# Four graph layers on eight cores: loads split over two queues, a padding mask per graph, and a new static order on every engine

## The diff under test

The first constants are split in two, so that the layer 0 weights come alone; ACT issues the first features, the rest of the early constants and the features of graph 3, and SP the other loads in a new order, with the 697 KB of other constants behind the adjacency of all four graphs. The padding mask gets a place per graph, in the buffer of the transposed adjacency, whose load now waits until `edges1` has read the mask. The lists of PE, ACT, POOL and DVE are written anew. The four `bias_rel` steps of layer 3 stand early in PE's list and hold banks D, F, G and H from there to the end of layer 3; the steps between, from there to the last graph's turn in layer 3, use A, B, C and E. ACT's copies of the second layer's weights stand behind layer 0's first graph. DVE does `finish1(0)` ahead of `shift(1, 0, 1)`. The steps themselves are otherwise the same, but for waits.

```diff
-        pad = sb("pad", [P, NT, N])
+        pad = adjT_sb
...
             def load_adjT(g):
+                sp.wait_ge(sem("l1_edge"), g + 1)
                 sp.dma_start(adjT_sb[g][:], adjT[g]).then_inc(sem(f"adjT_loaded_{g}"), 16)
 
-            sp.dma_start(cst[:, 0:EARLY], consts[:, 0:EARLY]).then_inc(sem("early_consts"), 16)
-            load_xT(0)
+            sp.dma_start(cst[:, 0:FIRST], consts[:, 0:FIRST]).then_inc(sem("w0_loaded"), 16)
             load_adj(0)
             load_xT(1)
-            load_x0(0)
-            sp.dma_start(cst[:, EARLY:SPLIT], consts[:, EARLY:SPLIT]).then_inc(sem("consts"), 16)
             load_adj(1)
             load_xT(2)
-            load_xT(3)
             load_adj(2)
+            load_x0(0)
+            load_adj(3)
+            sp.dma_start(cst[:, EARLY:SPLIT], consts[:, EARLY:SPLIT]).then_inc(sem("consts"), 16)
             load_x0(1)
-            load_adj(3)
...
PE
-            pe.wait_ge(sem("early_consts"), 16)
             spread(0, 1, 0, name="A"); spread(0, 0, 0, name="B"); project(0, 0, name="C"); project(0, 1, name="D")
-            project(0, 2, name="A"); project(0, 3, name="C"); spread(0, 0, 1, name="D"); spread(0, 1, 1, name="A")
...
+            spread(0, 0, 1, name="D"); spread(0, 1, 1, name="A"); project(0, 2, name="C"); spread(0, 1, 2, name="C")
...
+            turn_scores(0, 1, 0, name="H"); aggregate(0, 0, name="H"); turn_scores(0, 0, 1, name="G")
+            turn_scores(0, 1, 1, name="F"); bias_rel(0, name="D"); back01(0, 0, name="H"); bias_rel(1, name="G")
+            bias_rel(2, name="F"); turn_scores(0, 3, 1, name="H"); bias_rel(3, name="H")
...
ACT
-            copy_weights(0); copy_weights(1); split_bias(); copy_he(0, 0); copy_he(0, 1); copy_he(0, 2)
...
+            act.dma_start(xT_sb[0][:], xT[0]).then_inc(sem("xT_loaded_0"), 16)
+            act.dma_start(cst[:, FIRST:EARLY], consts[:, FIRST:EARLY]).then_inc(sem("ident_loaded"), 16)
+            act.dma_start(xT_sb[3][:], xT[3]).then_inc(sem("xT_loaded_3"), 16)
+            copy_weights(0); copy_he(0, 0); copy_he(0, 1); copy_he(0, 2); leaky(0, 1, 0); copy_he(0, 3)
...
POOL
-                gp.tensor_tensor(edge1[g][:], edge1[g][:], pad[:], ALU.add).then_inc(sem("l1_edge"), 1)
+                gp.tensor_tensor(edge1[g][:], edge1[g][:], pad[g][:], ALU.add).then_inc(sem("l1_edge"), 1)
...
DVE
-                if g:
-                    dve.wait_ge(sem("l1_edge"), g)
-                dve.tensor_scalar(pad[:], adj_sb[g][:], EPS, NEG, ALU.is_le, ALU.mult).then_inc(sem("l0_edge"), 1)
+                dve.tensor_scalar(pad[g][:], adj_sb[g][:], EPS, NEG, ALU.is_le, ALU.mult).then_inc(sem("l0_edge"), 1)
...
-            dve.wait_ge(sem("early_consts"), 16)
-            extend0(); edges0(0); maxima(0, 1, 0); maxima(0, 0, 0); offsets(0, 0); edges0(1); maxima(0, 0, 1)
...
-            shift(1, 0, 0); maxima(1, 0, 1); offsets(1, 1); finish0(2); shift(1, 1, 1); shift(1, 0, 1); finish1(0)
...
+            dve.wait_ge(sem("w0_loaded"), 16)
+            extend0(); edges0(0); maxima(0, 1, 0); maxima(0, 0, 0); edges0(1); offsets(0, 0); maxima(0, 1, 1)
...
+            shift(0, 0, 3); offsets(1, 1); finish0(2); shift(1, 1, 1); finish1(0); shift(1, 0, 1); finish0(3)
...
```

More of the change, by code:

```diff
@@ L40 @@
     WIDTH += _n
+FIRST = OFFSET["ident"][0]
 EARLY = OFFSET["w1"][0]
@@ L249, in spread @@
                 else:
+                    pe.wait_ge(sem("ident_loaded"), 16)
                     pe.wait_ge(sem(f"l{a}_he"), g + 1)
@@ L467, in _ @@
                 pe.matmul(bank_of["H"][:, 0:P], ones[:], ones[:], start=True, stop=True)
-            pe.wait_ge(sem("early_consts"), 16)
             spread(0, 1, 0, name="A"); spread(0, 0, 0, name="B"); project(0, 0, name="C"); project(0, 1, name="D")
-            project(0, 2, name="A"); project(0, 3, name="C"); spread(0, 0, 1, name="D"); spread(0, 1, 1, name="A")
-            spread(0, 0, 2, name="C"); spread(0, 0, 3, name="B"); spread(0, 1, 2, name="E")
-            spread(0, 1, 3, name="F"); turn_scores(0, 0, 0, name="D"); turn_scores(0, 1, 0, name="G")
@@ new lines, in _ @@
+            spread(0, 0, 2, name="B"); project(0, 3, name="E"); spread(0, 1, 3, name="E"); spread(0, 0, 3, name="A")
+            turn_scores(0, 2, 0, name="D"); turn_scores(0, 3, 0, name="F"); turn_scores(0, 0, 0, name="G")
+            turn_scores(0, 1, 0, name="H"); aggregate(0, 0, name="H"); turn_scores(0, 0, 1, name="G")
+            turn_scores(0, 1, 1, name="F"); bias_rel(0, name="D"); back01(0, 0, name="H"); bias_rel(1, name="G")
+            bias_rel(2, name="F"); turn_scores(0, 3, 1, name="H"); bias_rel(3, name="H")
@@ new lines, in _ @@
+            turn_scores(0, 2, 1, name="B"); turn_x1(0, name="A"); aggregate(0, 1, name="B"); project(1, 0, name="C")
+            back01(0, 1, name="B"); spread(1, 0, 0, name="C"); spread(1, 1, 0, name="E")
+            turn_scores(0, 0, 2, name="E"); turn_scores(0, 1, 2, name="B"); turn_x1(1, name="C")
+            project(1, 1, name="C"); turn_scores(0, 3, 2, name="E"); turn_scores(0, 2, 2, name="B")
+            spread(1, 1, 1, name="C"); spread(1, 0, 1, name="A"); turn_scores(0, 2, 3, name="E")
@@ new lines, in _ @@
+            turn_scores(0, 3, 3, name="C"); turn_scores(1, 3, 0, name="C"); aggregate(0, 2, name="B")
+            turn_scores(1, 0, 0, name="C"); turn_scores(1, 1, 0, name="E"); turn_scores(1, 2, 0, name="A")
+            back01(0, 2, name="B"); turn_scores(0, 1, 3, name="E"); aggregate(1, 0, name="A")
+            turn_scores(0, 0, 3, name="C"); back01(1, 0, name="A"); aggregate(0, 3, name="C")
+            turn_scores(1, 3, 1, name="E"); turn_scores(1, 2, 1, name="B"); turn_x1(2, name="C")
+            back01(0, 3, name="E"); project(1, 2, name="C"); turn_scores(1, 1, 1, name="B")
@@ new lines, in _ @@
+            turn_scores(1, 0, 1, name="A"); spread(1, 0, 2, name="C"); turn_x2(0, name="B"); aggregate(1, 1, name="A")
+            conv1(0, name="C"); turn_x1(3, name="B"); places(0, name="E"); back01(1, 1, name="A")
+            taps_high(0, 4, 0, name="C"); project(1, 3, name="B"); taps_high(4, 8, 0); distances(0, name="E")
+            spread(1, 1, 2, name="A"); spread(1, 1, 3, name="B"); taps_high(8, 13, 0); turn_x2(1, name="E")
+            taps_high(13, 17, 0); conv1(1, name="A"); taps_low(0, 9, 0); message(0, name="E")
@@ new lines, in _ @@
+            taps_high(0, 4, 1, name="A"); spread(1, 0, 3, name="E"); taps_high(4, 8, 1); places(1, name="B")
+            taps_high(8, 13, 1); message(1, name="E"); taps_high(13, 17, 1); taps_low(9, 17, 0)
+            turn_scores(1, 2, 2, name="B"); taps_low(0, 9, 1); distances(1, name="C"); taps_low(9, 17, 1)
+            turn_scores(1, 1, 2, name="E"); turn_scores(1, 3, 2, name="B"); turn_scores(1, 0, 2, name="A")
+            turn_scores(1, 1, 3, name="C"); turn_scores(1, 0, 3, name="E"); state_new(0, name="B")
@@ new lines, in _ @@
+            aggregate(1, 2, name="A"); turn_scores(1, 3, 3, name="E"); turn_scores(1, 2, 3, name="B")
+            state_new(1, name="C"); back01(1, 2, name="A"); gather(0, name="E"); aggregate(1, 3, name="C")
+            gather(1, name="B"); back01(1, 3, name="C"); gate_early(1, 0, name="E"); gate_early(0, 0, name="B")
+            gate_high(1, 0); gate_high(0, 0); gate_low(1, 0); gate_low(0, 0); gate_early(0, 1, name="A")
+            turn_x2(2, name="E"); gate_high(0, 1); gate_early(2, 0, name="B"); gate_low(0, 1); conv1(2, name="C")
@@ new lines, in _ @@
+            gate_high(2, 0); gate_low(2, 0); gate_early(2, 1, name="A"); state_new(2, name="E"); gate_high(2, 1)
+            gate_low(2, 1); message(2, name="B"); taps_high(0, 4, 2, name="C"); places(2, name="A")
+            taps_high(4, 8, 2); turn_x2(3, name="B"); taps_high(8, 13, 2); distances(2, name="A")
+            gate_early(1, 1, name="E"); message(3, name="B"); gate_high(1, 1); conv1(3, name="A"); gate_low(1, 1)
+            taps_high(13, 17, 2); gather(2, name="B"); places(3, name="A"); taps_low(0, 9, 2); state_new(3, name="E")
@@ new lines, in _ @@
+            taps_low(9, 17, 2); distances(3, name="A"); gate_early(1, 2, name="C"); gate_early(0, 2, name="E")
+            gate_high(1, 2); gate_high(0, 2); gate_low(1, 2); gate_low(0, 2); back2(0, name="A"); back2(1, name="B")
+            gate_early(2, 2, name="C"); taps_high(0, 4, 3, name="E"); gate_high(2, 2); taps_high(4, 8, 3)
+            gate_low(2, 2); taps_high(8, 13, 3); taps_high(13, 17, 3); gather(3, name="A"); taps_low(0, 9, 3)
+            back2(2, name="B"); taps_low(9, 17, 3); gate_early(0, 3, name="A"); gate_early(2, 3, name="C")
@@ new lines, in _ @@
+            gate_early(1, 3, name="E"); gate_high(0, 3); gate_high(2, 3); gate_low(0, 3); gate_low(2, 3)
+            gate_high(1, 3); gate_low(1, 3); turn_h(0, name="A"); turn_h(1, name="B"); turn_h(2, name="E")
+            convolve_root(0); relate(0, name="A"); convolve_root(1); back2(3, t=0, name="B"); relate(1, name="C")
```

(77 more changed lines are left out.)

16 lines of the change are left out of this document (removed).

## The computation

```python
def gat0(x, adj, W, a):            # 4 heads of 32 features
    h = heads(x @ W)
    e = e_i[:, :, :, None] + e_j[:, :, None, :]
    e = where(e > 0, e, 0.2 * e)
    e = where(adj > 0, e, -9e15)
    return softmax(e) @ h
def gat1(x, adj, Wp, w, bias):
    s = leaky(s_left + s_right + adj * we, 0.2) + -9e15 * (adj <= 1e-5)
    return leaky(x + softmax(s) @ h + bias, 0.5)
def conv_gru(x, ...):              # adjacency is not used here, mask = the graph
    xconv = relu(bn(conv17(relu(bn(conv1(x))))) + x)
    xnmp  = (exp(-dist(x @ wse)) * mask) @ relu(x @ wmsg + bmsg)
    return gru([xconv, xnmp], x)
def graph_conv(x, adj, ...):
    h = layernorm(x) * gamma + beta
    return x + relu(adj @ h @ Wrel + brel + h @ Wroot)

for layer in (gat0, gat1, conv_gru, graph_conv):
    x = layernorm(x + layer(x, ...))
```

## Where the time went without the edit

| what | value |
|---|---|
| time, median of 3 runs | 154.31 us (lowest 154.07, highest 164.24) |
| span of the profiled execution, slowest core | 152.8 us (cores 151.6 to 152.8) |
| PE busy | 120.7 us (79%) |
| PE weight loads | 104.6 us (68%) |
| DVE busy | 122.0 us (80%) |
| ACT busy | 97.5 us (64%) |
| POOL busy | 48.2 us (32%) |
| DVE line 896 (`shift`) | 32.5 us in 64 instructions, mean 575 ns |

### One profiled run, no edit

One profiled execution on the slowest core, in us unless ns is written; L12 is line 12 of the kernel. 1 busy time (PEld: TensorE's weight loads), 2 busy tenths in 40 slices (PEclk: granted clock), 3 DMA queues, 4 the chain that ended last, 5 costly groups with the idle time before them and its releaser, 6 DMA issues.

```text
span 152.8 us, 3056 instructions; the slowest of 8 cores (151.6 to 152.8 us)
## 1 busy us (share of the span) xinstructions
PE 120.7 (79%) x1008; PEld 104.6 (68%) x1008; DVE 122.0 (80%) x442; ACT 97.5 (64%) x223; POOL 48.2 (32%) x95
## 2 busy tenths in 40 slices
PE   7815946005798659859899999999999999999960
PEld 7615934005457347538579998899979999998950
DVE  1196899999999999999997779881569994567993
ACT  4004929942738989698599998825883568128361
POOL 7608835898092210023242000001001700020542
PEclk9995699965559999999999999999999999999997
DMA  4799971000000000000000000000000000000012
GB/s 122 167 287 355 298 263 38 2 0 0 2 0 0 0 6 0 0 4 0 0 4 0 2 0 0 4 0 0 4 2 0 4 0 0 2 0 4 0 43 94
DMA packets 3471, 6.54 MB, mean 43 GB/s; under 512 B 384, under 2 KB 2048, under 8 KB 3328
## 3 DMA queue, kind: packets, MB, share of 16 engines
q1 hardware_dynamic: 3456, 6.35, 14.0%
HBM read 5.83 MB, written 0.52 MB: 42 GB/s over the span
## 4 chain that ended last, share of the span: by engine, by line
PE 49%; DVE 31%; DMA 6%; issue 4%; ACT 4%; SPq 2%; POOL 2%; POOLq 0%; DVEq 0%
DVE area L896 13%; DVE area L868 7%; DMA xT<-in_xT 6%; PE bank_E L346 4%; PE bank_E L352 3%; PE bank_E L347 3%; ACT area L528 2%; PE bank_A L352 2%; PE bank_A L347 2%; PE bank_A L346 2%; PE bank_D L347 2%; PE bank_D L346 2%; PE bank_D L352 2%; PE bank_C L284 1%; PE bank_B L284 1%
## 5 line engine op out<-in xcount | busy, mean ns | idle before, releaser
L770 POOL TENSOR_TENSOR stat<-stat,mhalf 128x2 f32<-128x2 f32 (+2 forms) x18 | 13.7, 761 | 84.8 <-DVE stat L842 65.6
L896 DVE SCALAR_TENSOR_TENSOR area<-area,small 128x256 f32<-128x256 f32 x64 | 32.5, 575 | 2.4 <-ACT area L528 2.4
L528 ACT ACTIVATE area<-area,small 128x256 f32<-128x256 f32 x64 | 26.8, 498 | 1.0 <-DVE small L885 1.0
L551 ACT ACTIVATE x<-area,stat 128x128 f32<-128x128 f32 x16 | 7.0, 487 | 6.3 <-POOL stat L773 6.2
L720 POOL TENSOR_TENSOR w_lo<-w_raw,w_hi 128x256 fp32r<-128x256 f32 x13 | 10.2, 827 | 1.5 <-ACT w_hi L658 1.5
L269 PE MATMUL bank_C<-cst,area 128*128 128x128 f32 x12 | 2.8, 376 | 9.5 <-DVE area L896 9.5
L346 PE MATMUL bank_E<-h_hi,w_lo 128*128 128x256 f32 x34 | 8.8, 294 | 0.3 <-ACT h_hi L590 0.3
L269 PEld LDWEIGHTS bank_C<-cst,area 128*128 128x128 f32 x12 | 1.9, 192 | 10.0 <-DVE area L896 9.9
L347 PE MATMUL bank_E<-h_hi,w_hi 128*128 128x256 f32 x34 | 8.4, 281 | 0.0
L535 ACT ACTIVATE area<-bank_A 128x512 f32<-128x512 f32 x8 | 4.8, 595 | 4.1 <-PE bank_A L269 4.0
L346 PEld LDWEIGHTS bank_E<-h_hi,w_lo 128*128 128x128 f32 x34 | 6.4, 189 | 0.7 <-issue 0.7
(11 more groups left out here) (485 smaller groups left out, 422.1 us busy)
## 6 DMA issues: line engine op xcount, KB each, us to landing
w_raw<-in_consts SPq DMA_DIRECT2D x1, 1664.0 KB, 13.9
adj<-in_adj SPq DMA_DIRECT2D x4, 256.0 KB, 8.6
adjT<-in_adjT SPq DMA_DIRECT2D x4, 256.0 KB, 13.7
cst<-in_consts SPq DMA_DIRECT2D x1, 697.0 KB, 8.7
xT<-in_xT SPq DMA_DIRECT2D x4, 128.0 KB, 7.4
x<-in_x SPq DMA_DIRECT2D x4, 128.0 KB, 7.9
out<-area SPq DMA_DIRECT2D x3, 128.0 KB, 1.9
cst<-in_consts SPq DMA_DIRECT2D x1, 256.0 KB, 2.8
```

The costliest lines, as they stand in the source:

```text
L528: last = act.activation(low[g][:, hp, t, h, :], sc[g][:, hp, t, h, :], ACT.Identity, bias=small[a][g][:, 3, at:at + 1], scale=SLOPE)
L551: last = act.activation(dst[:, t, :], src[:, t, :], ACT.Identity, bias=stat[k][g][:, 11 * NT + t:11 * NT + t + 1], scale=stat[k][g][:, 10 ...
L770: last = gp.tensor_tensor(rstd, var, mhalf[:, 0:kinds * n].rearrange("p (k t) -> p k t", k=kinds), ALU.pow)
L896: last = dve.scalar_tensor_tensor(sc[g][:, hp, t, h, :], sc[g][:, hp, t, h, :], small[a][g][:, 2, at:at + 1], low[g][:, hp, t, h, :], ALU. ...
```

## A guess before measuring

DVE was taken to bound the kernel to about 75 us, then PE to 148; 2.2 + 0.5 + 0.5 + 1.2 = 4.4 us, less 0.5 for bank waits, leaves 3.9 us won and 150.4 us, range 147.0 to 154.4.

## Timing with the edit

The edit cost 1.3% of the run time.

The changed kernel takes 156.31 us (median of 4 runs, 156.01 to 156.55) against 154.35 us of the kernel before in the same rounds: a ratio of 1.0131, with a 95% interval of 1.0115 to 1.0147. It is 1.3% slower, where 150.4 us had been forecast. Ratios leave out single executions in a slower state of the chip, such as the 164.24 us of the kernel before. The profiled execution has a span of 154.5 us on the slowest core (152.6 to 154.5) against 152.8.

The account below looks back on a forecast made before the run.

Parts of the forecast that it names:

- Time is therefore won by letting DVE start earlier: First half, up to about 75 us: DVE was taken as the bound (16.65 of 17 us busy), so starting it earlier saves time.
- The head start: At the start of DVE's work: 2.2 us from two waits that should go, 0.5 us from the first adjacency's wait.
- `finish1(0)` ahead of one `shift`: DVE, end of layer 1 of the first graph: four instructions, 1.7 us, only moved, so counted as 0.5 us won.
- The bias steps: PE's full half: four steps of 0.31 us leave it for a stretch where PE has gaps, 1.2 us won.
- Four banks: PE's full half: turning over four banks instead of eight makes claims wait for ACT or DVE reads, 0.5 us lost.
- a rival of 6 us: PE's full half: about 60 bank claims wait 0.1 us more each, kernel takes 156.4 us; no separate chance given.

## Review

### Why the prediction was wrong

The forecast was 150.4 us, 3.9 us faster; the kernel became 1.96 us slower (156.31 us).

**Main cause.** The new lists leave PE idle for 5.70 us at 43 to 49 us, and for 2.41 and 2.12 us shortly before 22 us. In these waits the granted clock of TensorE goes from 2.4 to 1.2 GHz (at 20.1 and at 47.5 us on the slowest core) and stays there for about 10 us, and the new lists have DVE waiting for just the PE steps that follow: 0.55 us behind an aggregate of 3.64 us, which took 1.93 before, and 1.68 us behind nine microseconds of transposes and projections at half clock. When 50 filler matmuls that nobody reads keep PE busy in its waits, with the lists otherwise unchanged, the kernel takes 153.93 us, its first convolution tap starts at 74.5 us in place of 77.0, and from 16 to 65 us DVE is busy for 46.75 us in place of 44.48 (47.82 in the kernel before). So 2.4 to 2.6 us of the 5.9 us between the forecast and the measured time are the clock. The Trainium skill ("TensorE: Matmul & The Clock Gate", section "HAM oscillation — how this bites in real kernels") says of a matmul kernel whose PE waits for data between bursts that each burst starts at the low clock and pays for it; the trace agrees, with four transposes in 1.06 us after the long wait and 0.60 before it.

**The step that failed** was to carry the microseconds of an earlier start to the end because DVE bounds the first half: "Time is therefore won by letting DVE start earlier". That holds only while the list keeps DVE full. The prediction took DVE's load as a property of the stage; it was one of the old order. With the new loads alone, in the old lists, the granted clock up to 51 us is about as low as in the change (0.72 from 16 to 33 us and 0.70 from 33 to 51, against 0.70 and 0.71), and DVE is still busy for 47.86 of the 49 us from 16 to 65. The new lists keep it busy for 44.48. The old lists even leave PE idle for 9.46 us at one place, and DVE has other work there. The prediction read single moves out of the new lists and never asked which PE step each DVE step would then wait for.

**The head start itself was right, its worth at the end was not.** Some 2.7 us had been forecast from earlier loads and from copies and projections taken out of DVE's way. By 16 us DVE has 2.6 us more done (9.90 us busy against 7.26). With the loads and these few moves alone, in the old lists, the kernel takes 153.03 us, a ratio of 0.9916: 1.3 us, half of the forecast, reach the end even there. With the new lists nothing of it reaches the first tap (77.01 us against 77.09).

**`finish1(0)` ahead of one `shift`**, which ends layer 1 of the first graph sooner, was booked at 0.5 us. It ends about 2 us earlier (71.0 against 73.0 us on the slowest cores), but the first graph's first convolution starts at 76.42 us against 76.05. PE's list has the transposes of the moved `shift` (72.63 us) and the second graph's aggregate, which needs them (74.56 us), ahead of it, so the step that was passed over came back on PE's path. Nothing was kept; no run isolates it.

**The bias steps** of layer 3 were booked at 1.2 us on PE's full half (layer 2, from the first convolution tap to the last gate, where PE is hardly ever idle). Put back to layer 3 they make the kernel take 157.08 us, 0.8 us more, and lengthen PE's last stretch, behind the last gate, by 1.57 us (11.38 against 9.81). The kind was right and the place was not. The 0.31 us read for a step was the first of its two matmuls; with the second it is 0.43 us in that place of the chain, and 0.24 us for the step right behind it.

**Four banks.** As the early bias steps hold four of the eight PSUM banks, PE turns over the other four. This was booked at 0.5 us, with a rival of 6 us that would take the kernel to 156.4 us. With the bias late, spreading the same steps over eight banks brings the stretch from the first tap to the last gate from 61.11 to 60.34 us on the median core and the time from 157.08 to 156.05 us: 0.8 to 1.0 us, a little more than booked. That the measured 156.31 us lies beside the rival's 156.4 is luck: the banks cost about 1 us and not 6.5. In all, holding the four banks for the bias about pays for itself.

**What was not seen.** From the first tap to the last gate PE now needs 61.12 us in place of 59.67. Besides the 0.78 us of the banks, the new order moved a `message` and a `spread` (0.44 us each) behind the first tap and a `turn_x1` (0.22 us) ahead of it: 0.66 us. The two make up the 1.45 us. This move was read from the traces and has no run of its own.

**The sum.** As an estimate from these figures, the 5.9 us are 2.4 to 2.6 of the clock, 1.4 of the head start that the old lists lose as well, 0.5 of `finish1(0)`, 0.4 of the bias steps, 0.3 to 0.5 of the banks beyond what was booked, and 0.7 of the moved steps: 5.7 to 6.1. They come from different runs, and none has all of them.

**What stays open.** With the fillers the kernel is still 0.9 us above the loads with the old lists (153.93 against 153.03 us), although its first tap is earlier (74.5 against 75.4): it gives this back in PE's full half. What the low clock that the fillers left costs (6.8 to 10.2 us of it between 21 and 39 us), and which of the old lists' order on DVE and ACT hides the slow clock, was not tried.

### What to carry to other kernels

An engine with spare time still matters when it answers the busy one: after moving a list, look for the longest waits of PE, at the granted clock behind them, and at whether the busy engine waits for what PE does next. A head start is worth what the order of the next stage lets through, so time the loads with the old order before a new order is put on top. Where a wait of PE can't be taken out, a few matmuls into columns that nobody reads can be worth more than they cost; in the run of 153.93 us they opened no new sum in a bank that held one.
